# Fewer weight columns in the transposes of an attention kernel, and 100 contracted rows in its score products

**Profiler page.** How to read it: one execution, slowest core, us unless ns; L and a number is a source line. 1 busy time by engine, 2 the same in 40 slices (tenths; PEclk the granted TensorE clock), 3 DMA queues, 4 the chain that set the end, 5 groups by cost and what they waited for, 6 DMA issues and landing times.

```text
span 543.8 us, 9184 instructions
## 1 busy us (share of the span) xinstructions
PE 505.0 (93%) x3051; PEld 366.7 (67%) x3051; DVE 354.5 (65%) x1094; ACT 265.0 (49%) x495; POOL 192.8 (35%) x281
## 2 busy tenths in 40 slices
PE   7998989899998999999899999999999999999992
PEld 3866647596666889666688876668678666777530
DVE  6597736768679685876968498666862444444247
ACT  2737753265774336577432557762241444444114
POOL 4202320210432741042274103337247155555612
PEclk9999999999999999999999999999999999999997
DMA  8992000000000220000021061059240599868594
GB/s 279 359 373 82 2 1 1 1 0 1 1 2 11 103 72 0 0 0 0 0 76 65 1 224 44 1 163 284 73 134 18 154 299 303 168 115 229 57 312 156
DMA packets 42981, 56.59 MB, mean 104 GB/s; under 512 B 4391, under 2 KB 33997, under 8 KB 42816
## 3 DMA queue, kind: packets, MB, share of 16 engines
q1 hardware_dynamic: 35264, 47.59, 27.4%
q0 software_dynamic: 7680, 8.53, 8.5%
HBM read 34.34 MB, written 26.35 MB: 112 GB/s over the span
## 4 chain that ended last, share of the span: by engine, by line
PE 46%; DVE 16%; DMA 8%; issue 6%; ACT 4%; POOL 2%; DVEq 0%; POOLq 0%; ACTq 0%; SPq 0%
PE ps L592 7%; PE ps L864 5%; PE ps L664 5%; PE ps L637 4%; DMA OT<-slots_dram 4%; PE ps L678 3%; PE ps L880 3%; PE ps L689 3%; DVE stats L1179 2%; PE ps L790 2%; POOL slots_dram L492 2%; PE ps L615 2%; PE ps L717 2%; DMA acc_dram<-V,tok 2%; PE ps L722 1%
## 5 line engine op out<-in xcount | busy, mean ns | idle before, releaser
L1327 DVE TENSOR_REDUCE mx<-ps 128x4 f32<-128x1024 f32 (+2 forms) x96 | 95.1, 1040 | 21.9 <-PE ps L640 20.3
L514 POOL TENSOR_SCALAR_AFFINE_SELECT probs<-probs 128x256 f32<-128x256 f32 x128 | 50.7, 408 | 141.8 <-ACT probs L1015 127.2
L492 POOL DMA_INDIRECT slots_dram<-xn,slot x64 | 63.1, 986 | 37.4 <-issue 37.4
L1015 ACT ACTIVATE probs<-ps 128x896 f32<-128x896 f32 x64 | 57.6, 917 | 12.1 <-PE ps L664 10.4
L637 PE MATMUL ps<-KTe,QT 128*128 128x256 f32 (+3 forms) x128 | 44.5, 360 | 1.2 <-ACT KTo L989 1.0
L864 PE MATMUL ps<-weights,act_sb 128*128 128x352 f32 x128 | 43.2, 460 | 0.1
L678 PE MATMUL ps<-probs,V 128*32 128x128 f32 (+3 forms) x512 | 38.6, 436 | 1.3 <-POOL probs L514 1.3
L637 PE MATMUL ps<-KTo,QT 128*128 128x256 f32 (+3 forms) x128 | 39.6, 321 | 0.0
L664 PE MATMUL ps<-QT,KTe 128*128 128x512 f32 (+3 forms) x128 | 34.4, 350 | 2.8 <-ACT QT L1028 2.0
L592 PE MATMUL ps<-xnT_high,swgu_high 128*128 128x512 f32 x88 | 36.8, 419 | 0.2
L1104 ACT ACTIVATE act_sb<-ps,wn_sb 128x128 f32<-128x128 f32 x64 | 20.0, 364 | 33.7 <-PE ps L857 33.7
(11 more groups left out here) (189 smaller groups left out, 1154.6 us busy)
## 6 DMA issues: line engine op xcount, KB each, us to landing
weights<-in_wgu SPq DMA_DIRECT2D x32, 352.0 KB, 5.8
slots_dram<-probs SPq DMA_DIRECT2D x1, 4352.0 KB, 20.7
acc_dram<-act_sb SPq DMA_DIRECT2D x2, 2176.0 KB, 21.2
OT<-slots_dram SPq DMA_DIRECT2D x32, 136.0 KB, 3.7
weights<-acc_dram SPq DMA_DIRECT2D x8, 512.0 KB, 6.9
weights<-in_wd SPq DMA_DIRECT2D x20, 192.0 KB, 5.7
probs<-in_wd SPq DMA_DIRECT2D x12, 192.0 KB, 5.5
acc_dram<-probs SPq DMA_DIRECT2D x4, 512.0 KB, 3.1
```

The source lines that it names most:

```text
L492: nc.gpsimd.indirect_dma_start(slots_dram, bass.IndirectOffsetOnAxis(ap=slot[:, t, k:k + 1].bitcast(u32), axis=0), xn[:, t, :], None, boun ...
L514: last = nc.gpsimd.affine_select(out=v, in_=v, compare_op=ALU.is_ge, fill=nothing, base=0, pattern=[[0, 2], [1, P]], channel_multiplier=-1)
L1015: o = go(pA[c % 2][:, heads[0], :], z[:, 0:896], ACT.Exp)
L1327: v.tensor_reduce(mx[:, t, 4 * c + heads[0]:4 * c + heads[0] + n], z, AX, ALU.max).then_inc(drained[ph.slot("max", c, i)], 1)
```

**Timings so far.**

- median of 3 runs: 549.33 us (547.53 to 551.27)
- the profiled execution: 545.53 us, span 543.8 us, granted TensorE clock 0.993
- PE (matmul) busy: 505.0 us (93%)
- PEld (weight load) busy: 366.7 us (67%)
- VectorE busy: 354.5 us (65%)
- ScalarE busy: 265.0 us (49%)
- GpSimd busy: 192.8 us (35%)

**Reference program.**

```python
b, s, _ = x.shape
q = (x @ w_q.T).reshape(b, s, NH, HD).transpose(0, 2, 1, 3)
k = (x @ w_k.T).reshape(b, s, NH, HD).transpose(0, 2, 1, 3)
v = (x @ w_v.T).reshape(b, s, NH, HD).transpose(0, 2, 1, 3)
score = jnp.einsum('bhqd,bhkd->bhqk', q, k) * scale
score = jnp.where(mask, -jnp.inf, score)      # causal
attn = jax.nn.softmax(score, axis=-1)
o = jnp.einsum('bhqk,bhkd->bhqd', attn, v)
...
x = x + _layernorm(_L0_attn_ref(_layernorm(x, axis=-1), ...), axis=-1)
x = x + _layernorm(_L0_ffn_ref(_layernorm(x, axis=-1), ...), axis=-1)
```

**Change tried.** The stack transposes load the first 100 of 128 columns of `qs` and `ks` as weights and write 100 rows of PSUM; the drains read and write 100 partitions. The score and maximum products contract over these 100 rows. The turned maxima load 36 columns of `negmax`, those from column 64 + 4t on, so that the wanted rows land in rows 0 to 3 and 32 to 35 of PSUM in place of 64 to 67 and 96 to 99. The order of the work, its waits and the number of instructions stay.

```diff
--- before.py
+++ after.py
@@ -23,6 +23,10 @@
 PAIRS = NH // 2
 PART = 3 * HD
 MROW = 2 * PART
+
+PROWS = MROW + 4
+
+NEG_LO, NEG_ROWS = P // 2, P // 4 + 4
 GROUPS = 4
 
 
@@ -634,8 +638,8 @@
 
 
                     for n, hh in enumerate(heads):
-                        mm(z[:, n * stride:n * stride + keys], QT[:, 2 * c + hh // 2, t * P:t * P + P],
-                           KT[hh % 2][:, 2 * c + hh // 2, 0:keys], start=n % both == 0, stop=False)
+                        mm(z[:, n * stride:n * stride + keys], QT[0:PROWS, 2 * c + hh // 2, t * P:t * P + P],
+                           KT[hh % 2][0:PROWS, 2 * c + hh // 2, 0:keys], start=n % both == 0, stop=False)
                     for first in range(0, len(heads), both):
                         last = mm(diagonal[:, first:first + both, :], ident_b[:, :], tri_b[:, None, :].to_broadcast([P, both, P]),
                                   start=False, stop=True)
@@ -647,7 +651,7 @@
                     idle_work(ps_of(ph, "mT", c), 9)
                 pe.wait_ge(negmax_ready, b * GROUPS + (c + 1))
                 for t in range(TB):
-                    last = mm(ps_of(ph, "mT", c)[:, t * P:t * P + P], negmax[:, 4 * t:4 * t + P], ident_r[:, :], start=True, stop=True)
+                    last = mm(ps_of(ph, "mT", c)[0:NEG_ROWS, t * P:t * P + P], negmax[:, NEG_LO + 4 * t:NEG_LO + 4 * t + NEG_ROWS], ident_r[:, :], start=True, stop=True)
                 last.then_inc(filled[ph.slot("mT", c)], 1)
 
             def scores(ph, c, which):
@@ -657,7 +661,7 @@
                     wait_free(pe, ph, "sT", c, i)
                     z = ps_of(ph, "sT", c, i)
                     for n, hh in enumerate(heads):
-                        kt, qt = KT[hh % 2][:, 2 * c + hh // 2, :], QT[:, 2 * c + hh // 2, :]
+                        kt, qt = KT[hh % 2][0:PROWS, 2 * c + hh // 2, :], QT[0:PROWS, 2 * c + hh // 2, :]
                         blocks = ((0, 0), (1, S)) if part == "a" else ((2, n * S), (3, n * S + 2 * P))
                         for kb, o in blocks:
                             w = S - kb * P
@@ -714,12 +718,12 @@
                         idle_work(ps_of(ph, "qT", t), 4)
                     pe.wait_ge(stack_ready, b * TB + (t + 1))
                     for r in range(PAIRS):
-                        last = mm(ps_of(ph, "qT", t)[:, r * P:r * P + P], qs[:, t % 2, r, :], ident_r[:, :], start=True, stop=True)
+                        last = mm(ps_of(ph, "qT", t)[0:PROWS, r * P:r * P + P], qs[:, t % 2, r, 0:PROWS], ident_r[:, :], start=True, stop=True)
                     last.then_inc(filled[ph.slot("qT", t)], 1)
                     for n in range(2):
                         wait_free(pe, ph, "kT", t, n)
                         for r in range(PAIRS // 2):
-                            last = mm(ps_of(ph, "kT", t, n)[:, r * P:r * P + P], ks[:, t % 2, n * (PAIRS // 2) + r, :], ident_r[:, :],
+                            last = mm(ps_of(ph, "kT", t, n)[0:PROWS, r * P:r * P + P], ks[:, t % 2, n * (PAIRS // 2) + r, 0:PROWS], ident_r[:, :],
                                       start=True, stop=True)
                         last.then_inc(filled[ph.slot("kT", t, n)], 1)
                     if shared and t == 1:
@@ -980,13 +984,13 @@
                         shared_high(1)
                 for t in range(TB):
                     wait_filled(act_e, ph, "qT", t)
-                    go(QT[:, :, t * P:t * P + P], ps_of(ph, "qT", t)[:, :].rearrange("p (r q) -> p r q", r=PAIRS),
+                    go(QT[0:PROWS, :, t * P:t * P + P], ps_of(ph, "qT", t)[0:PROWS, :].rearrange("p (r q) -> p r q", r=PAIRS),
                        ACT.Copy).then_inc(drained[ph.slot("qT", t)], 1)
                     wait_filled(act_e, ph, "kT", t, 1)
                     half = PAIRS // 2
-                    z = ps_of(ph, "kT", t, 1)[:, 0:half * P].rearrange("p (r q) -> p r q", r=half)
+                    z = ps_of(ph, "kT", t, 1)[0:PROWS, 0:half * P].rearrange("p (r q) -> p r q", r=half)
                     for i, column in enumerate((K_EVEN, K_ODD)):
-                        last = go(KT[i][:, half:PAIRS, t * P:t * P + P], z, ACT.Copy, scale=cst[:, column:column + 1])
+                        last = go(KT[i][0:PROWS, half:PAIRS, t * P:t * P + P], z, ACT.Copy, scale=cst[0:PROWS, column:column + 1])
                     last.then_inc(drained[ph.slot("kT", t, 1)], 1)
                     if shared and t == 1:
                         gate(ph, b, 1)
@@ -1024,7 +1028,7 @@
                 def negated_maxes(c):
                     wait_filled(act_e, ph, "mT", c)
                     for r in range(2):
-                        o = P // 2 + r * (P // 4)
+                        o = P // 2 + r * (P // 4) - NEG_LO
                         last = go(QT[MROW:MROW + 4, 2 * c + r, :], ps_of(ph, "mT", c)[o:o + 4, 0:S], ACT.Copy)
                     last.then_inc(drained[ph.slot("mT", c)], 1)
 
@@ -1311,9 +1315,9 @@
                 def keys(t):
                     wait_filled(dve, ph, "kT", t, 0)
                     half = PAIRS // 2
-                    z = ps_of(ph, "kT", t, 0)[:, 0:half * P].rearrange("p (r q) -> p r q", r=half)
+                    z = ps_of(ph, "kT", t, 0)[0:PROWS, 0:half * P].rearrange("p (r q) -> p r q", r=half)
                     for i, column in enumerate((K_EVEN, K_ODD)):
-                        last = v.tensor_scalar(KT[i][:, 0:half, t * P:t * P + P], z, cst[:, column:column + 1], None, ALU.mult)
+                        last = v.tensor_scalar(KT[i][0:PROWS, 0:half, t * P:t * P + P], z, cst[0:PROWS, column:column + 1], None, ALU.mult)
                     last.then_inc(drained[ph.slot("kT", t, 0)], 1)
 
                 def reduced(c, which):
```

**Outcome.** The kernel now needs 0.99% less time.

| | before | after |
|---|---|---|
| median | 549.1 us (547.5 to 551.27, 7 runs) | 544.06 us (540.37 to 545.37, 7 runs) |
| ratio | | 0.9901, 95% interval 0.9873 to 0.9928 |
| profiled execution | 545.53 us, span 543.8 us | 540.37 us, span 538.6 us |
| granted TensorE clock | 0.993 | 0.993 |
| PE / PEld busy | 505.0 / 366.7 us | 497.3 / 358.2 us |

The kernel became 1.0% faster, 5.0 us by the medians, beside a forecast of 5 us. Lines in the new file stand four lower: L717 is now L721, L722 L726, L650 L654, L637 L641, L664 L668.

A forecast was written before the change was run, and what follows sets the result against it. The prediction took TensorE, paced by its weight loads, as the bound: 4.0 us from stack transposes and 1.8 us from turned maxima, 5.8 us less some 0.8 us, so 5 us of 549.3: 544.3 us, 8 in 10 between 540.5 and 548.5.

The forecast's parts named there:

- The price per weight column: TensorE's weight loads: 0.86 ns per column, so 24 ns less for 100 columns and 79 ns less for 36.
- Rows had no price: Score and maximum products over 100 rows in place of 128: nothing counted, as no row of the profile prices a row.
- The term of the stack transposes: Last three batches, seven of eight groups of eight on the chain: 56 x 24 ns, 1.3 us a batch, 4.0 us.
- The first batch was called empty: First batch's stack transposes wait for VectorE's drains, 1.2 us in two waits, so little gain was expected there.
- The term of the turned maxima: Turned maxima: 50 of 79 ns each, 0.2 us per group, some nine of 16 groups on the chain, 1.8 us.
- the first group of heads of batches 2 to 4 pays nothing: Turned maxima of group 0, claimed for each batch: they wait behind the gate for ScalarE, so not counted.
- the 0.8 us taken off for waits on VectorE's maxima: Deduction from the 5.8 us gain: some 0.8 us swallowed by waits on VectorE's maxima, leaving 5 us.
- The rival that lost: TensorE's smaller loads or products cost 20 ns on each of 256 transposes, about 554.5 us; slower by over 1%: 0.05.

**Why the total came out right, and its terms not.**

**The price per weight column was right.** The prediction took 0.86 ns per column from two loads, 24 ns for the 28 columns fewer of a stack transpose and 79 ns for the 92 fewer of a turned maximum. Measured: the load fell from 192 to 168 ns, and to 111 ns at 36 columns. Eight transposes take 0.68 to 0.71 us in place of 0.84 to 0.89 us, so each gave 20 to 23 ns: weight loads of 128 columns had set their pace. The Trainium skill, page "TensorE: Matmul & The Clock Gate", section "LDWEIGHTS (loading the stationary operand)", says that a load's time goes with its columns at 1.2 per ns and not with the contracted rows. The trace agrees on the slope, (192 - 168) / 28 = 0.86 ns per column; the whole record of 192 ns is longer than the 107 ns that columns alone would make by that rule, an estimate from the page.

**Rows had no price, as forecast.** Score and maximum products over 100 rows in place of 128, changed alone, kept the weight loads at 190 and 191 ns, and the kernel's lateness moved by less than 0.1 us through three and a half batches.

**The term of the stack transposes was sized wrong: 4.0 us forecast, 1.8 us measured.** The prediction took each of the three later batches to have seven of its eight groups of eight transposes on the chain of waits, and counted the first batch as nothing. All 256 transposes shed some 0.17 us per eight, 5.4 us of TensorE's time. With them and the products alone changed, 0.51 us of that reached the path in the first batch and 0.38, 0.40 and 0.50 us in the other three. The step that failed is the one from "these groups lie on the chain of waits" to "so their saving is the kernel's". The chain named TensorE, but ScalarE and VectorE, which copy the results out of PSUM (the drains), ran only a few tenths of a microsecond behind it, and TensorE needs the buffers that they free. TensorE's timeline before and after shows it, at the last K transposes of the second tile and the shared expert's product behind them. Before:

```profile
211.95 0.72 PE L722 MATMUL ps<-ident_r,ks 128*128 128x128 f32 x5
212.51 0.45 PE L592 MATMUL ps<-xnT_high,swgu_high 128*128 128x512 f32 x1
```

After:

```profile
209.25 0.57 PE L726 MATMUL ps<-ident_r,ks 128*100 128x128 f32 x4
209.89 0.50 PE L596 MATMUL ps<-xnT_high,swgu_high 128*128 128x512 f32 x1
```

And ScalarE's drain that frees the buffer of that product, before and after:

```profile
211.55 0.72 ACT L989 ACTIVATE KTo<-ps,cst 128x512 fp32r<-128x512 f32 x1
```

```profile
209.11 0.72 ACT L993 ACTIVATE KTo<-ps,cst 100x512 fp32r<-100x512 f32 x1
```

Before, the drain ends at 212.27 us and TensorE comes to the product at 212.51 us: no wait, 0.24 us of slack. After, the drain ends at 209.83 us and the product starts at 209.89 us, right behind it, and the chain of waits now passes from one to the other:

```profile
209.11 0.73 ACT KTo L993
209.84 0.04 issue
209.89 3.05 PE ps L596 x12
```

ScalarE can't come earlier: it takes up the first drain of QT straight behind its copies of the batch's projections, 1.09 us after the first transpose in both kernels (210.07 and 207.64 us), and works without a pause until the drain above ends. From the batch's first transpose (208.98 and 206.55 us) to this product 0.19 us is gained, although the four groups of eight take 0.7 us less. VectorE does the same two tiles on, with its reduction of the first row maxima, before and after:

```profile
218.17 1.22 DVE L1327 TENSOR_REDUCE mx<-ps 128x4 f32<-128x1024 f32 x1
```

```profile
215.53 1.21 DVE L1331 TENSOR_REDUCE mx<-ps 128x4 f32<-128x1024 f32 x1
```

Before, it ends at 219.39 us and TensorE comes to the next maximum product at 219.59 us. After, it ends at 216.74 us and that product starts at 216.80 us. At the end of the stretch, where TensorE turns the batch's first maxima, it waits 0.35 us for VectorE in place of 0.22 us, so that took a share as well. The test was to let the K drains copy only 16 of 128 columns, which cut them from about 0.7 to about 0.3 us and left most keys out of the attention. With these short drains the kernel with 100 columns passed the stretch from the third batch's first transpose to its first turned maxima 0.92 us faster than the one with 128; with full drains it was 0.26 us. So the saving went to drains that ScalarE and VectorE can't hurry: a drain of 100 partitions takes the same 0.72 us as one of 128.

**The first batch was called empty, and was not.** The prediction expected next to nothing there because of two waits on VectorE's drains. The waits were read rightly, and they grew with the change, from 0.61 and 0.60 us to 0.86 us each. But the other groups kept part of their saving: 0.43 us between the batch's first transpose and its first turned maxima, and the kernel was 0.49 us ahead there.

**The term of the turned maxima was too small: 1.8 us forecast, 3.0 us measured.** They were changed alone too. Four of them went from 0.63 to 0.40 us, 0.23 us per group in place of the forecast 0.20 us. The larger miss is the count: 13 groups of four heads out of 16 pay, not nine, 4 in the first batch and 3 in each other one, 13 x 0.23 = 3.0 us. They pay in full because of what stands right behind them. In all but the last group of a batch these are the first maximum products of the next group, whose end lets VectorE begin a row of six reductions. The second and third group of the third batch, before (TensorE turns their maxima at 235.21 and 244.98 us):

```profile
236.63 6.00 DVE L1327 TENSOR_REDUCE mx<-ps 128x4 f32<-128x1024 f32 x6 [1.57 <-PE ps L640]
246.44 5.99 DVE L1327 TENSOR_REDUCE mx<-ps 128x4 f32<-128x1024 f32 x6 [2.98 <-PE ps L640]
```

After (at 232.38 and 241.92 us):

```profile
233.58 6.00 DVE L1331 TENSOR_REDUCE mx<-ps 128x4 f32<-128x1024 f32 x6 [1.35 <-PE ps L644]
243.15 6.00 DVE L1331 TENSOR_REDUCE mx<-ps 128x4 f32<-128x1024 f32 x6 [2.75 <-PE ps L644]
```

VectorE starts 1.42 and 1.46 us after the first turned maximum before, and 1.20 and 1.23 us after it with the change. The 6 us that follow are as long as they were, so the whole group moves forward. Behind the last group of a batch its value products follow at once on TensorE. Whether TensorE had waited just ahead of the turned maxima makes no difference: it had at the second group (0.79 us in both kernels) and had not at the third. The chain of waits misses the third group; it passes there from the value products to ScalarE.

That the first group of heads of batches 2 to 4 pays nothing was foreseen: there ScalarE comes to the turned rows only after the shared expert's gate (0.90 us of waiting for VectorE ahead of its copy in batch 2), TensorE waits for that copy, and with the turned maxima alone changed the kernel was 0.95 us ahead both before and behind it in batch 2. In the first batch, which has no gate, the first group does pay, 0.24 us; the prediction had counted it out as well.

**The main cause of the measured 1.0%** is therefore the 36-column load of the turned maxima, 3.0 of the 4.7 us gained before the experts (changed alone, ratio 0.994, 0.9901 to 0.9978); the 100-column loads of the stack transposes bring the rest (changed with only the products beside them, 0.9957, 0.9927 to 0.9986). That the total came out right was luck: one term had 2.2 us too much, the other 1.2 us too little, and the 0.8 us taken off for waits on VectorE's maxima, for which no row was given, covered the rest. The remaining 0.6 us between the spans arose among the experts, where nothing was changed. In their first 46 us TensorE waited 2.3 us for gathered rows before and 1.6 us after, and no run ties this to the change.

**The rival that lost.** The way to a slower kernel was that loads of fewer than 128 columns or products of 100 rows lose a faster path or make TensorE drain, with 554.5 us. No such cost shows: after four 36-column transposes the next product starts 0.24 us from the first, before it was 0.47 us.

**What to carry to other kernels.**

Where small products follow each other with a new stationary operand each, count weight columns, not rows or streamed columns: a dropped zero column takes 0.86 ns off the load's record here, and 0.7 to 0.8 ns off the pace of a row of transposes going from 128 to 100 (0.6 ns going to 36), at no cost elsewhere. Before summing a saving along the chain of waits, look how far behind the engines are that free the buffers: the gain ends where that slack ends (0.24 us here, against 0.7 us saved). A tiny step whose end starts another engine's long row of work can pay in full, however small its share of busy time, and even where the chain of waits doesn't name it.

**Not expected of the hardware.**

The granted clock fell for a few microseconds in single executions of kernels that hardly differ from one another. With the products alone changed, TensorE was busy 5.41 of the 6 us up to 330 us and then 4.79 of 6 us, in which the clock fell to 1.2 GHz, and it stayed there until 346 us although TensorE was busy all the time from 336 us on; the changed kernel had 1.00 throughout 324 to 346 us. The five falls in the traces of the three partial changes have one thing in common. They came within 2 us after a wait of TensorE of 1.2 to 1.3 us: with the products alone changed behind the waits that end at 332.42 and 396.46 us, with the stack transposes and products changed behind those at 48.65 and 331.45 us, with the turned maxima alone behind the one at 387.61 us. The same waits pass without a fall in the kernels before and after (1.20 us up to 332.21 and 328.19 us), so a wait of this length isn't enough by itself, and no run tells what else it takes. One such stretch cost 5.6 us, more than the whole change, and it makes a single time worthless for effects of this size; outside such stretches the start times kept their distance from kernel to kernel within 0.1 us.
